# Gathers of a mixture of experts from tokens split in two parts, and block owners read quad by quad

## The edit

`places` gets a buffer of its own, of the type float32r, and so do two parts of the normalized tokens: `tokens_high` is the ScalarE copy of `xn` into float32r, `tokens_low` what VectorE finds left of it. Each gather product becomes two products of float32r operands, high and low, into the same sum. The weighed places go to another buffer, so that they no longer wait for the gathers. `load_owners` reads one quad's owners at a time: quad 2's ahead of the first copy, those of quads 3 and 4 in steps 1 and 2 of the mixture, ahead of their copies; layer 2's reads leave layer 1's attention for layer 2's mixture.

```diff
@@ -329,14 +329,18 @@
     M.q_high[0] = heads_first(parts_over("queries_high_0", 8 * NT)[:, :])
+    tokens = parts_over("tokens_split", 2 * NB * D, KD * PAIR_SLOTS + 3 * D)
+    M.tokens_low, M.tokens_high = [tokens[0:S, n * NB * D:(n + 1) * NB * D].rearrange("p (b d) -> p b d", b=NB) for n in range(2)]
     shared = sb("queries_or_hidden", [128, 2 * 8 * NT])
...
     M.ctx_high = parts_over("ctx_high", KD * NB * CE)[:, :].rearrange("p (k b t) -> p k b t", k=KD, b=NB)
+    places = parts_over("places", NB * PAIR_SLOTS)
     parts = sb("query_parts_or_active", [128, KD * NB * CE])
     M.qparts = parts[0:S, 0:HEADS * STACK * 16 // 2].bitcast(BF16).rearrange("p (h d n) -> p h d n", h=HEADS, n=STACK)
-    M.places = parts[0:S, 0:NB * PAIR_SLOTS].rearrange("p (b n) -> p b n", b=NB)
+    M.places = places[0:S, :].rearrange("p (b n) -> p b n", b=NB)
+    M.weighed_places = [home[0:S, 0:NB * PAIR_SLOTS].rearrange("p (b n) -> p b n", b=NB) for home in (weights, weights, scores)]
     M.answers = parts[:, 0:GROUPS * D].rearrange("p (q d) -> p q d", q=GROUPS)
@@ -454,6 +458,7 @@
     M.answers_split = steps("answers_high", range(E))
+    M.tokens_split = {n: steps(f"tokens_{n}", [(L, b) for L in range(3) for b in range(NB)]) for n in ("high", "low")}
     M.scattered = steps("scattered", list(range(E)))
@@ -912,15 +917,16 @@
         for b in entries:
-            pe.wait_ge(M.xn_ready.sem, M.xn_ready.at((f"f{L}", b)))
+            pe.wait_ge(M.tokens_split["low"].sem, M.tokens_split["low"].at((L, b)))
             for n in which:
...
                     out = bank(M, names[n])[:, k * own:(k + 1) * own] if n == 0 else bank(M, names[n])[:, 0:OVER_SLOTS]
-                    op = pe.matmul(out, M.xn[:, b, k * 128:(k + 1) * 128], columns, start=b == 0 and (n > 0 or k == 0),
-                                   stop=b == NB - 1, skip_group_check=n == 0)
+                    for low, tokens in enumerate((M.tokens_high, M.tokens_low)):
+                        op = pe.matmul(out, tokens[:, b, k * 128:(k + 1) * 128], columns, start=(b, low) == (0, 0) and (n > 0 or k == 0),
+                                       stop=(b, low) == (NB - 1, 1), skip_group_check=n == 0)
                 if b == NB - 1:
@@ -983,7 +989,7 @@
             name = f"sT{L}.{b}"
-            turn(name, [(bank(M, name)[:, q * S:(q + 1) * S], M.places[:, b, q * 128:(q + 1) * 128]) for q in range(QUADS)])
+            turn(name, [(bank(M, name)[:, q * S:(q + 1) * S], M.weighed_places[L][:, b, q * 128:(q + 1) * 128]) for q in range(QUADS)])
         if L < 2:
@@ -1248,8 +1254,6 @@
                 keep_stack(L, 1)
-            if (L, hh) == (1, HEADS_ALL - 2):
-                load_owners(2)
             if hh == AT_SPREAD:
@@ -1269,11 +1273,22 @@
         keep_sums(L, 1)
+        if L < 3:
+            high_tokens(L, 0)
         for name, _ in fillers(L)[0]:
...
             keep_xT(f"f{L}", 1)
+        if L < 3:
+            high_tokens(L, 1)
+
+    def high_tokens(L, b):
+
+        act.wait_ge(M.values_mixed.sem, M.values_mixed.at((L, HEADS_ALL // 2 - 1)))
+        act.wait_ge(M.xn_ready.sem, M.xn_ready.at((f"f{L}", b)))
+        act.activation(M.tokens_high[:, b, :], M.xn[:, b, :], ACT.Copy)\
+            .then_inc(M.tokens_split["high"].sem, M.tokens_split["high"].one((L, b)))
 
@@ -1307,12 +1322,13 @@
 
-    def load_owners(L):
+    def load_owners(L, q):
 
         act.wait_ge(M.owners_known.sem, M.owners_known.at(L))
-        groups = sorted(set(COPIES_UP[L]["act"] + COPIES_DOWN["act"]))
-        M.owners[L, "act"] = {m: act.value_load(M.pairs[L].at[0:1, m:m + 1], min_val=0, max_val=(E - 1) * PIECE[L])
-                              for m in range(OVERS) if m % GROUPS in groups}
+        owners = M.owners.setdefault((L, "act"), {})
+        for g in sorted(set(COPIES_UP[L]["act"] + COPIES_DOWN["act"])):
+            m = GROUPS * (q - 2) + g
+            owners[m] = act.value_load(M.pairs[L].at[0:1, m:m + 1], min_val=0, max_val=(E - 1) * PIECE[L])
 
@@ -1338,6 +1354,7 @@
         if L == 2:
+            load_owners(L, 2)
             copy_up(L, over[0])
@@ -1345,12 +1362,14 @@
             if i == 0 and L < 2:
-                load_owners(L)
+                load_owners(L, 2)
                 copy_up(L, over[0])
...
             if i + 2 in over[1:]:
+                if i in (1, 2):
+                    load_owners(L, i + 2)
                 copy_up(L, i + 2)
@@ -1623,8 +1642,6 @@
                 weigh_pairs(2)
-            if (L, hh) == (1, HEADS_ALL - 3):
-                load_owners(2)
             if L == 2 and hh - AT_PLACE in range(3 * NB):
@@ -1633,9 +1650,21 @@
         attend(L, 1)
+        if L < 3:
+            low_tokens(L, 0)
+        if L == 2:
+            load_owners(L, 2)
         add_attention(L, 1)
...
         norm(f"f{L}", (1,))
+        if L < 3:
+            low_tokens(L, 1)
+
+    def low_tokens(L, b):
+
+        dve.wait_ge(M.tokens_split["high"].sem, M.tokens_split["high"].at((L, b)))
+        dve.tensor_tensor(M.tokens_low[:, b, :], M.xn[:, b, :], M.tokens_high[:, b, :].bitcast(F32), ALU.subtract)\
+            .then_inc(M.tokens_split["low"].sem, M.tokens_split["low"].one((L, b)))
 
@@ -1879,7 +1908,7 @@
             return dve.tensor_scalar(to, ranks, slot, None, ALU.is_equal)
-        return dve.scalar_tensor_tensor(to, ranks, slot, to, ALU.is_equal, ALU.add)
+        return dve.scalar_tensor_tensor(to, ranks, slot, to.bitcast(F32), ALU.is_equal, ALU.add)
 
@@ -1895,15 +1924,15 @@
         own, overs = GROUPS * GROUP * 2, small["ranks"][:, GROUP:]
-        if b == 0:
-            for name, _ in gather_units(L):
-                filled(name)
-        P, static = M.pairs[L], M.places[:, b, 0:own].rearrange("p (e c) -> p e c", e=E)
-        dve.tensor_tensor(static, static, P.weight[:, b, :].unsqueeze(2).broadcast_to([S, E, GROUP]), ALU.mult)
-        for k, to in enumerate((M.places[:, b, own:], M.weighed)):
+        if (L, b) == (2, 0):
+            dve.wait_ge(M.k_parts.sem, M.k_parts.at("3"))
+        P, to_all = M.pairs[L], M.weighed_places[L]
+        static, weighed = [buf[:, b, 0:own].rearrange("p (e c) -> p e c", e=E) for buf in (M.places.bitcast(F32), to_all)]
+        dve.tensor_tensor(weighed, static, P.weight[:, b, :].unsqueeze(2).broadcast_to([S, E, GROUP]), ALU.mult)
+        for k, to in enumerate((to_all[:, b, own:], M.weighed)):
             op = dve.tensor_scalar(to, overs, P.slot[:, k, b:b + 1], P.share[:, k, b:b + 1], ALU.is_equal, ALU.mult)
         then(op)
-        op = dve.tensor_tensor(M.places[:, b, own:], M.places[:, b, own:], M.weighed, ALU.add)
+        op = dve.tensor_tensor(to_all[:, b, own:], to_all[:, b, own:], M.weighed, ALU.add)
         if b == NB - 1:
@@ -1936,12 +1965,13 @@
 
-    def load_owners(L):
+    def load_owners(L, q):
 
         dve.wait_ge(M.owners_known.sem, M.owners_known.at(L))
-        groups = sorted(set(COPIES_UP[L]["dve"] + COPIES_DOWN["dve"]))
-        M.owners[L, "dve"] = {m: dve.value_load(M.pairs[L].at[0:1, m:m + 1], min_val=0, max_val=(E - 1) * PIECE[L])
-                              for m in range(OVERS) if m % GROUPS in groups}
+        owners = M.owners.setdefault((L, "dve"), {})
+        for g in sorted(set(COPIES_UP[L]["dve"] + COPIES_DOWN["dve"])):
+            m = GROUPS * (q - 2) + g
+            owners[m] = dve.value_load(M.pairs[L].at[0:1, m:m + 1], min_val=0, max_val=(E - 1) * PIECE[L])
 
```

## The program it belongs to

```python
def _L1_ffn_ref(x, gate_w, gate_b, w1, b1, w2, b2):
    logits = jnp.einsum('bsd,ed->bse', x, gate_w) + gate_b
    probs = jax.nn.softmax(logits, axis=-1)
    topk_vals, topk_idx = jax.lax.top_k(probs, K)
    h = jax.nn.relu(jnp.einsum('bsd,edh->bseh', x, w1) + b1)
    expert_out = jnp.einsum('bseh,eho->bseo', h, w2) + b2
    sel = jnp.take_along_axis(expert_out, topk_idx[..., None], axis=2)
    return jnp.sum(sel * topk_vals[..., None], axis=2)
...
x = x + jnp.tanh(g_xattn[1]) * _L1_xattn_ref(_layernorm(x, axis=-1), ctx_1024, ctx_1024, ...)
x = x + jnp.tanh(g_ffn[1]) * _L1_ffn_ref(_layernorm(x, axis=-1), ...)
```

## The kernel as it stood

| | before |
|---|---|
| time, median of 3 | 538.99 us (538.16 to 539.82) |
| profiled execution: time, span of its slowest core | 538.59 us, 536.8 us |
| spans of the 8 cores | 526.0 to 536.8 us |
| granted clock of the 8 cores, of full speed | 0.912 to 0.939 |
| TensorE busy | 472.5 us (88%) |
| VectorE busy, ScalarE busy, GpSimd busy | 320.2, 255.5, 85.5 us |
| chain that ended last, by engine | TensorE 73%, VectorE 10%, ScalarE 7%, DMA 4%, issue 4% |
| gather products (L922) in that chain | 4% |

### Profiler output for the unedited kernel

How to read it: one execution, slowest core, us unless ns; L and a number is a source line. 1 busy time by engine, 2 the same in 40 slices (tenths; PEclk the granted TensorE clock), 3 DMA queues, 4 the chain that set the end, 5 groups by cost and what they waited for, 6 DMA issues and landing times.

```text
span 536.8 us, 11805 instructions; the slowest of 8 cores (526.0 to 536.8 us)
## 1 busy us (share of the span) xinstructions
PE 472.5 (88%) x4544; PEld 329.0 (61%) x4544; DVE 320.2 (60%) x862; ACT 255.5 (48%) x645; POOL 85.5 (16%) x70
## 2 busy tenths in 40 slices
PE   2979999979999997897889995998998998997695
PEld 2977787754443775775644575776554466775442
DVE  3668776535866457783468566665585545764522
ACT  4340454522666248484124415765554536774221
POOL 0310475006000048030060000023100000000000
PEclk9979999995999988687669997999998999999699
DMA  6550002496986930000009890005369999104040
GB/s 165 192 163 1 5 9 100 135 320 250 239 319 231 332 122 2 1 2 0 1 1 247 316 368 21 2 1 140 83 223 311 319 291 359 71 1 156 3 157 17
DMA packets 14171, 76.13 MB, mean 142 GB/s; under 512 B 3536, under 2 KB 4897, under 8 KB 9636
## 3 DMA queue, kind: packets, MB, share of 16 engines
q1 hardware_dynamic: 14116, 75.38, 43.2%
HBM read 66.30 MB, written 0.20 MB: 124 GB/s over the span
## 4 chain that ended last, share of the span: by engine, by line
PE 73%; DVE 10%; ACT 7%; DMA 4%; issue 4%; DVEq 1%; SPq 0%; ACTq 0%
PE ring L674 31%; PE ring L689 12%; PE wide L802 6%; PE wide L973 5%; PE ring L922 4%; PE wide L828 3%; DMA expert_weights<-in_experts 3%; PE ring L997 3%; PE wide L821 2%; ACT query_parts_or_active L1397 2%; PE ring L1102 1%; DVE queries_or_hidden L1548 1%; PE ring L973 1%; ACT weights L1218 1%; PE ring L751 1%
## 5 line engine op out<-in xcount | busy, mean ns | idle before, releaser
L689 PE MATMUL ring<-ident,weights 100*121 100x100 f32 x384 | 67.8, 288 | 11.3 <-ACT weights L1218 10.6
L689 PEld LDWEIGHTS ring<-ident,weights 100*121 100x121 f32 x384 | 56.4, 194 | 19.8 <-ACT weights L1218 15.5
L1165 ACT ACTIVATE queries_or_hidden<-ring 128x256 f32<-128x256 f32 (+4 forms) x83 | 36.5, 443 | 59.0 <-PE ring L674 40.1
L1548 DVE COPY queries_or_hidden<-ring 121x300 f32<-121x300 f32 x96 | 44.4, 464 | 32.9 <-PE ring L689 32.4
L1540 DVE TENSOR_REDUCE negmax<-ring 100x1 f32<-100x361 f32 x96 | 49.0, 524 | 12.6 <-PE ring L674 12.2
L1218 ACT ACTIVATE weights<-scores_kept,negmax 100x361 f32<-100x361 f32 x64 | 37.9, 593 | 36.5 <-DVE negmax L1537 32.8
L828 PE MATMUL wide<-ident 128*128 128x112 bf16 x424 | 43.6, 233 | 0.0
L1218 ACT ACTIVATE weights<-ring,negmax 100x361 f32<-100x361 f32 x64 | 35.9, 564 | 15.1 <-DVE negmax L1540 15.1
L802 PE MATMUL wide<-queries_or_hidden,values 121*32 121x100 f32 x576 | 37.1, 268 | 3.7 <-issue 2.3
L828 PEld LDWEIGHTS wide<-ident 128*128 128x128 bf16 x424 | 31.9, 110 | 10.4 <-issue 7.7
L674 PE MATMUL ring<-keys,queries_or_hidden 128*32 128x256 f32 (+1 forms) x272 | 36.0, 384 | 0.0
(11 more groups left out here) (324 smaller groups left out, 990.8 us busy)
## 6 DMA issues: line engine op xcount, KB each, us to landing
expert_weights<-in_experts SPq DMA_DIRECT2D x17, 2048.0 KB, 12.4
expert_weights<-in_experts SPq DMA_DIRECT2D x8, 1536.0 KB, 15.7
keys<-key_parts SPq DMA_DIRECT2D x16, 361.0 KB, 7.4
wide_values<-key_parts SPq DMA_DIRECT2D x8, 361.0 KB, 7.1
matrices<-in_matrices SPq DMA_DIRECT2D x2, 1280.0 KB, 10.1
keys<-in_experts SPq DMA_DIRECT2D x1, 2048.0 KB, 20.4
expert_weights<-in_matrices SPq DMA_DIRECT2D x1, 1280.0 KB, 8.1
expert_weights<-in_wk SPq DMA_DIRECT2D x2, 512.0 KB, 7.3
```

Source lines behind the costliest of these rows:

```text
L689: op = pe.transpose(o, i, ident[0:rows, 0:rows])
L1165: act.activation(dst, src, fn, **kw).then_inc(done.sem, done.one(name))
L1548: dve.tensor_copy(M.probsT[:, hh % 4, :], bank(M, name)[0:KP, 0:KT * S]).then_inc(done.sem, done.one(name))
```

## Expected

TensorE was taken to bound the kernel, waiting or at half speed at both places touched. 539.0 - 7.0 (layer 1's attention) - 4.5 (mixtures 0 and 1) + 3.0 (layer 2's mixture) = 530.5 us, range 526.0 to 535.0 us.

## On the chip

New time over old: 0.9962, so close to no change.

The changed kernel takes 536.44 us (median of 20 runs, 532.76 to 539.32) against 538.92 us for the kernel before beside it (20 runs): ratio 0.9962, 95% interval 0.9946 to 0.9978. It is faster by 0.4%, some 2 us, where 8.5 us were forecast. In some executions of every kernel the cores of one die have a lower granted clock and take some per cent longer; the ratios here leave those out, and the last two experiments, where most executions were such, give stage times and no ratio.

What follows compares the result with a forecast made beforehand.

Steps and rivals of the forecast that it cites:

- the one I named: End of layer 1's attention: without reads of layer 2's owners, last heads about 5 us earlier, products some 2 us faster; -7.0 us.
- the gathers' gain: Mixtures of layers 0 and 1: own and overflow gathers 1.7 and 1.8 us less; -2.0 us layer 0, -2.5 us layer 1.
- priced a read at 0.50 us: Layer 1's mixture: VectorE's owner reads cost 0.50 us each (4.48 us for 9); six come back in steps 1 and 2.
- first overflow copies start earlier: Layer 1's mixture: VectorE reads 3 owners and not 9 ahead of these copies, at 0.50 us each.
- priced the overflow gather by a row at half speed: Mixtures of layers 0 and 1: overflow gather takes 4.88 us; with 384 columns of the new kind about 3.1 us.
- the cheaper gather pays for the split: Layer 2's mixture: the gather's saving covers the split; with the reads now inside it, +3.0 us on this mixture.
- ScalarE's two reads: Layer 2's mixture: ScalarE's first two owner reads lie ahead of the own tokens' copy, about 1 us on the path.

Runs made afterwards that it cites:

- the last two experiments: Changed kernel with key-part transfers held back: layer 1's mixture 39.2 us; kernels before and after, also without GpSimd's key split: layer 0's mixture 55.2 and 54.1 us.

## Looking back

### Why the prediction was wrong

I predicted 530.5 us, 8.5 us less; the kernel took 536.44 us, 2 us less, outside my range. Stage times are means over the cores of one profiled execution each.

The main cause of the gain is the one I named: the reads of layer 2's owners left the end of layer 1's attention. I had put -7.0 us on it, and this stage shrank by 6.3 us: VectorE's idle time of 5.07 us is 0.98, and the projection fell from 3.46 to 1.97 us. With these reads put back and the split gathers kept, the stage took 5.5 us longer and the kernel had no gain left (ratio 1.0034, 0.9998 to 1.0070); with the reads moved and whole gathers, the kernel was as fast as the full change, within an interval of half a per cent (0.9954, 0.9907 to 1.0000, against 0.9962). The main cause of the small outcome is that the split gathers gave nothing net: the overflow steps of layers 0 and 1 waited for VectorE's copies of weights, and the copies for GpSimd's split of the next layer's keys, not for the gathers.

The step that failed is the gathers' gain, -2.0 us in layer 0's mixture and -2.5 us in layer 1's. Measured: +0.2 and -0.4 us. The gathers did shrink: on the mean of the cores the overflow gather ends 2.2 us (layer 0) and 3.3 us (layer 1) sooner after the count products. But the prediction put this on the path, and for the most part it was not on it. In layer 0, on the four cores of the kernel before with the shortest overflow gathers, VectorE's second pair of copies ends 16.2 us after the count products, where GpSimd's split ends. On seven cores of the change it ends at 16.2 us too, though their gathers end 0.1 to 1.2 us earlier. The mixture takes 54.9 to 55.0 us on these four, and 55.1 to 55.2 us on the five of the seven where TensorE kept full speed. Only on the four cores with longer gathers, at 55.7 to 56.4 us, was there something to win, and three cores of the change lost as much again (56.5 to 56.8 us), where TensorE came back from its idle time at half speed. In layer 1, with the reads moved and whole gathers, the mixture takes 39.2 to 39.5 us on five cores, with the split gathers 39.3 and 39.6 us on the best two. The kernel before already showed it: layer 1's overflow gather ran at full speed on two cores, and there the mixture took 44.2 and 44.0 us instead of 41.1 to 41.5. The copies began 11.1 to 11.2 us after the count products on every core, so TensorE stood 4 us instead of 1 and came back at half speed (timelines of cores 0 and 3):

```profile
265.17 2.85 PE L922 MATMUL ring<-query_parts_or_active,xn 100*128 100x384 f32 x8
...
273.60 0.40 PE L674 MATMUL ring<-up_bias,bias_of_over 24*32 24x256 bf16 x4 [4.00 <-DVE queries_or_hidden L1960]
273.93 1.94 PE L674 MATMUL ring<-wide_values,queries_or_hidden 128*32 128x256 f32 x16
```

```profile
271.55 4.79 PE L922 MATMUL ring<-query_parts_or_active,xn 100*128 100x384 f32 x8
...
279.02 0.29 PE L674 MATMUL ring<-up_bias,bias_of_over 24*32 24x256 bf16 x4 [1.09 <-ACT wide_values L1294]
279.24 1.07 PE L674 MATMUL ring<-wide_values,queries_or_hidden 128*32 128x256 f32 x16
```

Three things say more of where the gain went.

- In layer 1, the reads that the change put in step 2 meet the transfers of the next layer's key parts. I had priced a read at 0.50 us from nine reads in 4.48 us, ahead of any transfer. Three took 2.9 to 3.6 us on five of the eight cores. With the transfers held back and nothing else changed the mixture took 39.2 us instead of 41.6. That is 2.4 us, as much as the forecast gain of this mixture; the reads of the kernel before lay ahead of the transfers. The size varies with the execution: the same mixture took 40.3 us in the kernel with layer 2's reads put back, with long reads on two of its cores, and of the change's cores 41.6 to 43.2 us on the five with long reads and 39.3 and 39.6 us on the two with short ones.
- VectorE's first overflow copies are due sooner and stand longer behind GpSimd's split of the keys: on core 1 two copies, 0.75 us alone, took 4.13 us in layer 0 (2.54 us on this core before), and TensorE stood 1.5 us. The forecast that the first overflow copies start earlier was true, and in layer 0 worth nothing: they start 9.7 or 10.3 us after the count products before and 8.6 us now, and end at 12.7 to 12.8 us in both (but for one core of the change). In layer 1 it is what gain there is: the first copies end at 12.9 us instead of 16.1, and a core with short reads takes 39.3 us instead of 41.2. With the split of the keys and the early transfers taken from both kernels, the change is ahead by 1.1 us in either mixture instead of -0.2 and 0.4. Moving the split to a later place was no remedy: 1.4% slower, as it then held VectorE's small operations.
- I priced the overflow gather by a row at half speed, 4.88 us, and took it for what it always costs. At half speed the price was right (2.4 to 2.9 us now, 3.1 forecast). At full speed it was 2.85 us before and is 1.68 us now. In layer 0 three of the eight cores had 2.85 us before, the others 3.2 to 5.0; after the change seven of eight are at half speed there, 2.4 to 2.9 us, and their first up products take 1.94 us, because the gather ahead is shorter and the granted clock comes back at a later product. A product that is made cheaper right behind an idle stretch gives part of its gain back to the one behind it.

The second step that failed is "the cheaper gather pays for the split" in layer 2. I put +3.0 us on this mixture, all of it for the reads; it was +4.8 us. The reads were sized well enough, 2.7 us by themselves. The split cost 3.1 us by itself: the second gather waits for ScalarE's 0.42 us and VectorE's 1.15 us, one behind the other, TensorE stands 3.22 us and then runs at half speed, 2.86 us for up products that took 1.93. ScalarE's two reads, which I had put on the path with 1 us, cost nothing; VectorE's first three, which I had not counted, held the second gather by 0.3 to 1.0 us. The two sizes by themselves add up to 5.8 us, and 4.8 us is the least that five profiles of this mixture show: in four other kernels with the same layer 2 it took 60.0 to 61.1 us instead of 59.9.

With products of no work ahead of step 2 and between layer 2's gathers the changed kernel took 532.74 us (ratio 0.9920, 0.9894 to 0.9947, against 0.9962): up to 2 us of the loss is TensorE's half speed after its new idle stretches.

Open: the last 1 us or so of each gather's gain. Even without GpSimd's split and with later transfers the overflow gather ends 2.2 us (layer 0) and 2.3 us (layer 1) sooner and the mixture only 1.1 us. I would put this on the reads between the copies, as VectorE stands some 0.9 and 0.8 us there in layer 0 and did not before; no run took them away alone. Open too is attention 2, of whose 1.1 us one core makes half.

### What to carry to other kernels

Ask first what the next step waits for last: compare cores on which the operation happens to be short and long, and if the stage takes no less where it is short, making it cheaper brings nothing. Price an operation from rows at both speeds of TensorE's clock, and ask which speed the changed program will have at that place: work taken away behind an idle stretch is partly repaid at half speed. When something moves off a bad place, look at what else is in flight at the new one; a register read of 0.5 us was up to 1.2 us under a transfer, and that took back up to a whole mixture's gain. A conversion that a gather needs belongs where its input is made early: in a stage where the input comes last, as in layer 2, it is on the path in full.

### What the runs showed of the hardware

Register reads from SBUF can slow down while DMAs are in flight: ScalarE's six took 3.2 to 3.3 us alone and 5.7 to 8.2 us under the eight transfers of key parts (361 KB each), VectorE's nine 4.48 us alone and 7.0 to 8.6 us. They do not always: in the changed kernel without GpSimd's split, VectorE's three reads in step 2, 17.6 to 19.3 us after layer 1's count products, cost it 0.45 to 0.67 us on six cores, as without any transfer (0.45), though the last transfer landed at 22 us. The Trainium skill, page "SBUF — State Buffer", section "SBUF: two separate sides", says that engine ports and DMA ports cannot contend; whichever path these reads take, the measurement shows a delay, and it decides here.

VectorE's operations beside GpSimd's split of the keys stand until GpSimd's instruction ends. In the kernel with the keys' split moved, a VectorE operation on 100x4 elements began at 133.99 us and ended at 136.96, GpSimd's ran from 134.02 to 136.93. The timeline of core 1 of the changed kernel in layer 0:

```profile
123.95 1.39 POOL L2223 CAST key_parts<-scores_kept 128x1444 bf16<-128x1444 f32 x1 [35.88 <-DVE places L1911]
...
125.42 2.95 POOL L2224 TENSOR_TENSOR scores_kept<-scores_kept,key_parts 128x1444 f32<-128x1444 f32 x1
126.05 4.13 DVE L1952 COPY wide_values<-expert_weights 128x512 f32 x2
...
130.96 0.29 PE L679 MATMUL ring<-up_bias,bias_of_over 24*32 24x256 bf16 x4 [1.52 <-DVE wide_values L1952]
```

The same section of the Trainium skill says that the two share a pair of ports under a lock held for the full instruction; the trace agrees (4.13 us for two copies that take 0.75).

TensorE went from full to half speed behind idle stretches of 1.57, 2.06 and 3.22 us, and on other cores stayed at full speed behind ones of 1.5 to 1.8 us, and in another kernel behind one of 2.29 us. The Trainium skill, page "TensorE: Matmul & The Clock Gate", says that the throttled state is the default and that activity releases it: by that rule the products filled in should keep full speed, and the trace agrees in the row shown (1.07 us instead of 1.93); not on every core, as one ran layer 2's first up products in 3.61 us behind them.
